# Reordered tail of an RWKV and cross-attention kernel: pair 6's value products first, ScalarE normalising one head, the last norm read in PSUM

## The edit

In TensorE's tail, the value products of pair 6 now come ahead of the transposes of pair 7. GpSimd normalises only the first head of the last pair; ScalarE normalises the second, in two activations with the reciprocal as scale, at the head of its tail, and TensorE waits for that on a semaphore of its own. ScalarE's copy out of pair 6's products comes ahead of its copy of pair 7's transposes. In the last layer norm, TensorE waits for the residual sum directly, without the small VectorE copy between; ScalarE's copy of the rows from PSUM to SBUF is gone, and VectorE's statistics and its normalisation read the rows in PSUM.

```diff
--- before.py
+++ after.py
@@ -254,6 +254,7 @@
         max_s = sem("max_s")
         prob_s = sem("prob_s")
         norm_s = sem("norm_s")
+        last_norm_s = sem("last_norm_s")
         turn_s = sem("turn_s")
         probT_s = [sem(f"probT_s{h}") for h in range(2)]
         pv_s = sem("pv_s")
@@ -456,10 +457,10 @@
                 if name == "yst'":
                     rsqrt(mv3[:, :, 1], ve3[:, :], rstd3[:, :], ET, mean3, eps3, rstd3_s, b)
 
-            def normalise(b, p):
+            def normalise(section, b, p):
 
                 pool.wait_ge(rden_s, NP * b + (p + 1))
-                for h in range(2):
+                for h in range(1 if (section, p) == ("last", NP - 1) else 2):
                     x = prob[:, p % 2, h, :, :]
                     r = rden[:, p % 2, h, :].rearrange("p (i o) -> p i o", o=1).to_broadcast([P, ET, E])
                     pool.tensor_tensor(x, x, r, ALU.mult).then_inc(norm_s, 1)
@@ -486,7 +487,7 @@
                             for name in stages(section, p, w):
                                 stage(section, b, name)
                         if w == "norm":
-                            normalise(b, p)
+                            normalise(section, b, p)
                     if p == 4:
                         keep_z(section, b)
                     if p == 6 and section != "last":
@@ -678,11 +679,20 @@
 
             act.wait_ge(wv_lo_s, 2)
 
+            def normalise_last():
+
+                act.wait_ge(rden_s, NP * B)
+                par = (NP - 1) % 2
+                for it in range(ET):
+                    last = act.activation(prob[:, par, 1, it, :], prob[:, par, 1, it, :], ACT.Copy,
+                                          scale=rden[:, par, 1, it:it + 1])
+                last.then_inc(last_norm_s, 1)
+
             def tail():
+                normalise_last()
+                attended("tail", B - 1, NP - 2)
                 turned(B - 1, NP - 1)
-                attended("tail", B - 1, NP - 2)
                 attended("tail", B - 1, NP - 1)
-                stage("tail", B, "YT'")
 
             run_steps(act, step, tail)
 
@@ -873,16 +883,23 @@
                 ps, free = scratch(section, b, "Y'")
                 dve.wait_ge(zres_s, b)
                 dve.tensor_tensor(y_sb[:, :], ps[:, 0:E], zres[:, :], ALU.add).then_inc(free, 1)
+                if section == "tail":
+                    return
                 dve.wait_ge(free, use(section, "Y'", b)[2] + 1)
 
                 dve.tensor_copy(carrier[:, 1:2], carrier[:, 0:1]).then_inc(y_s, 1)
 
             def finish(section, b):
 
-                bank, _, before = use(section, "YT'", b)
-                dve.wait_ge(scr_free[bank], before + 1)
+                bank, ready, before = use(section, "YT'", b)
+                if section == "tail":
+                    dve.wait_ge(scr_ready, ready)
+                    rows = scr[bank][:, 0:E].rearrange("p (t n) -> p t n", t=ET)
+                else:
+                    dve.wait_ge(scr_free[bank], before + 1)
+                    rows = yn
                 for t in range(ET):
-                    last = dve.bn_stats(st3[:, t, :], yn[:, t, :])
+                    last = dve.bn_stats(st3[:, t, :], rows[:, t, :])
                     last.then_inc(stats3, 1)
                 wait_apart(stats3, 2 * b)
                 for t in range(ET):
@@ -891,8 +908,11 @@
 
             def finish_normed(section, b):
                 dve.wait_ge(rstd3_s, b)
+                rows = yn
+                if section == "tail":
+                    rows = scr[use(section, "YT'", b)[0]][:, 0:E].rearrange("p (t n) -> p t n", t=ET)
                 for t in range(ET):
-                    last = dve.tensor_scalar(yn[:, t, :], yn[:, t, :], mv3[:, t, 0:1], rstd3[:, t:t + 1],
+                    last = dve.tensor_scalar(yn[:, t, :], rows[:, t, :], mv3[:, t, 0:1], rstd3[:, t:t + 1],
                                              ALU.subtract, ALU.mult)
                 last.then_inc(yn_s, 1)
 
@@ -1168,7 +1188,10 @@
 
             def turn_probs(first, b, p):
                 for h in range(2):
-                    pe.wait_ge(norm_s, 16 * b + (2 * p + h + 1))
+                    if h == 1 and isinstance(b, int) and NP * b + p == NP * B - 1:
+                        pe.wait_ge(last_norm_s, 1)
+                    else:
+                        pe.wait_ge(norm_s, 16 * b + (2 * p + h + 1))
                     if not first:
 
                         pe.wait_ge(probT_s[h], NP * b + p)
@@ -1258,12 +1281,13 @@
                     read(section, b, f"V{p // 4}1")
 
             def tail():
+                attend(False, B - 1, NP - 2)
                 turn_probs(False, B - 1, NP - 1)
-                attend(False, B - 1, NP - 2)
                 output("tail", B, range(NP - 2))
                 attend(False, B - 1, NP - 1)
                 output("tail", B, range(NP - 2, NP))
-                output_to_rows("tail", B)
+                read("tail", B, "Y'")
+                turn(scratch("tail", B, "YT'"), y_sb).then_inc(scr_ready, 1)
                 output_turned("tail", B)
 
             pe.wait_ge(setup, START_STEPS)
```

## The computation

```python
score = jnp.einsum('bndi,bndj->bnij', rq, k) * SCALE
prob = jax.nn.softmax(score, axis=-1)
attn_vec = jnp.einsum('bnij,bndj->bndi', prob, v)
attn_vec = attn_vec.reshape(bsz, N_HEAD * D_HEAD, qlen)
attn_out = jnp.einsum('od,bdl->bol', Wo, attn_vec) + bo[None, :, None]
x = attn_out + z1ss
m = jnp.mean(x, axis=1, keepdims=True)
var = jnp.var(x, axis=1, keepdims=True)
return (x - m) * jax.lax.rsqrt(var + LN_EPS)
```

## Baseline

| What | Value |
|---|---|
| Time, median of 3 runs | 590.37 us (590.06 to 593.02) |
| Time of the profiled execution | 589.66 us |
| Span of the profiled execution | 587.9 us |
| TensorE matmul, busy | 550.4 us (94%) |
| VectorE, busy | 407.6 us (69%) |
| ScalarE, busy | 312.5 us (53%) |
| GpSimd, busy | 305.1 us (52%) |
| Granted TensorE clock, mean | 0.978 |
| VectorE's copy of pair 6's second head into `probT`, in the tail | 571.83 us, for 0.66 us |
| Last copy into `o_sb`, ahead of the last store | 585.40 us, for 0.42 us |

### Profiler output for the unedited kernel

One profiled execution on the slowest core, in us unless ns is written; L12 is line 12 of the kernel. 1 busy time (PEld: TensorE's weight loads), 2 busy tenths in 40 slices (PEclk: granted clock), 3 DMA queues, 4 the chain that ended last, 5 costly groups with the idle time before them and its releaser, 6 DMA issues.

```text
span 587.9 us, 12648 instructions
## 1 busy us (share of the span) xinstructions
PE 550.4 (94%) x4434; PEld 459.1 (78%) x4434; DVE 407.6 (69%) x899; ACT 312.5 (53%) x980; POOL 305.1 (52%) x319
## 2 busy tenths in 40 slices
PE   8979799989999999989999899989999899999995
PEld 7968688867887788867888688867888677778763
DVE  3556976797778577886779577886779567644552
ACT  1314246753675537663575536664475556655661
POOL 3362565374736576374745566464845555342441
PEclk9979979999999899999999899999999899999999
DMA  7900000000000000000000000000000000000000
GB/s 275 409 6 1 10 1 1 3 9 10 3 1 1 28 0 0 0 0 27 0 0 0 27 0 0 0 0 27 0 0 0 18 1 1 2 11 1 1 1 18
DMA packets 6077, 13.11 MB, mean 22 GB/s; under 512 B 992, under 2 KB 4640, under 8 KB 5280
## 3 DMA queue, kind: packets, MB, share of 16 engines
q1 hardware_dynamic: 6048, 12.72, 6.0%
HBM read 11.67 MB, written 1.05 MB: 22 GB/s over the span
## 4 chain that ended last, share of the span: by engine, by line
PE 61%; DVE 16%; ACT 12%; issue 6%; POOL 4%; POOLq 0%; DVEq 0%; ACTq 0%
PE qk_ps L1138 7%; PE s_ps L1164 6%; PE qk_ps L1139 6%; ACT prob L597 6%; PE t_ps L1177 6%; PE o_ps L1189 6%; PE scr L1020 5%; PE scr L1013 5%; PE scr L1152 4%; PE scr L1198 4%; DVE states L776 4%; PE o_ps L1273 3%; DVE nmax L861 2%; POOL hrstd L447 2%; ACT chain L566 2%
## 5 line engine op out<-in xcount | busy, mean ns | idle before, releaser
L465 POOL TENSOR_TENSOR prob<-prob,rden 128x512 f32<-128x512 f32 x128 | 138.5, 1104 | 100.2 <-DVE rden L869 100.2
L597 ACT ACTIVATE prob<-s_ps,nmax 128x256 f32<-128x256 f32 x256 | 119.5, 478 | 95.3 <-DVE nmax L861 95.3
L861 DVE TENSOR_REDUCE nmax<-s_ps 128x2 f32<-128x512 f32 x128 | 81.9, 680 | 33.9 <-PE s_ps L1164 33.9
L1138 PE MATMUL qk_ps<-z_sb,wqk_sb 128*128 128x128 f32 x512 | 103.1, 283 | 1.0 <-DVE z_sb L848 1.0
L1139 PE MATMUL qk_ps<-u_sb,wqk_sb 128*128 128x128 f32 x512 | 100.0, 277 | 0.0
L1138 PEld LDWEIGHTS qk_ps<-z_sb,wqk_sb 128*128 128x128 f32 x512 | 79.0, 194 | 5.4 <-issue 1.2
L424 POOL TENSOR_TENSOR chain<-states,kr_sb 128x512 f32<-128x512 f32 x32 | 45.6, 1437 | 69.6 <-DVE states L776 69.6
L1139 PEld LDWEIGHTS qk_ps<-u_sb,wqk_sb 128*128 128x128 f32 x512 | 78.7, 194 | 0.0
L1177 PE MATMUL t_ps<-ident,prob 128*128 128x128 f32 x512 | 68.0, 275 | 2.9 <-POOL prob L465 2.9
L1189 PE MATMUL o_ps<-probT,v_sb 128*64 128x256 f32 x512 | 69.4, 392 | 0.0
L1177 PEld LDWEIGHTS t_ps<-ident,prob 128*128 128x128 f32 x512 | 58.0, 142 | 8.1 <-POOL prob L465 5.2
(11 more groups left out here) (140 smaller groups left out, 1069.4 us busy)
## 6 DMA issues: line engine op xcount, KB each, us to landing
l0w_sb<-in_l0w SPq DMA_DIRECT2D x2, 1024.0 KB, 6.5
wqk_sb<-in_wqkv SPq DMA_DIRECT2D x1, 2048.0 KB, 12.6
wqk_sb<-in_winj SPq DMA_DIRECT2D x1, 2048.0 KB, 17.0
x_sb<-in_x SPq DMA_DIRECT2D x8, 128.0 KB, 2.3
u_in<-in_ctx_in SPq DMA_DIRECT2D x8, 128.0 KB, 2.1
prob<-in_wqkv SPq DMA_DIRECT2D x1, 1024.0 KB, 19.5
probT<-in_winj SPq DMA_DIRECT2D x1, 1024.0 KB, 21.4
out_z<-o_sb SPq DMA_DIRECT2D x8, 128.0 KB, 1.7
```

Source lines behind the costliest of these rows:

```text
L465: pool.tensor_tensor(x, x, r, ALU.mult).then_inc(norm_s, 1)
L597: last = act.activation(prob[:, par, h, it, :], s_ps[h][:, it, :], ACT.Exp, bias=nmax[:, par, h, it:it + 1], accum_out=prob_sum[:, par, h, ...
L861: dve.tensor_reduce(nmax[:, p % 2, h, :], s_ps[h][:, :, :], AX.X, ALU.max, negate=True).then_inc(max_s, 1)
L1138: pe.matmul(dst, wqk_sb[:, 0, lt, o], z_sb[:, lt * P:(lt + 1) * P], start=True, stop=False)
```

## A guess before measuring

A single chain in the tail, about 572 to 586 us, was taken to set the end; 1.35 + 0.2 + 0.4 - 0.1 = 1.85 us saved gave 588.5 us, range 587.5 to 590.2.

## Timing with the edit

New time over old: 0.9952, so close to no change.

The changed kernel takes 588.39 us, median of 7 runs (586.97 to 588.86), against 590.39 us for the kernel before in its 7 runs (589.95 to 593.02). The ratio is 0.9952, 95% interval 0.9933 to 0.9971: 2.0 us faster by the medians.

What follows compares the result with a forecast made beforehand.

Steps and rivals of the forecast that it cites:

- Projection starts earlier (products in the wait, ScalarE's head): Tail: pair 6's products fill TensorE's wait, eight transposes take 0.87 us, projection starts about 574.4 instead of 575.76, 1.35 us earlier.
- From the projection to the residual add, "as it was": TensorE's tail behind the projection's start: claimed to stay as it was, so no gain counted.
- Small VectorE copy and its hand-over: Last norm, behind the projection: the small copy and hand-over go, about 0.2 us gained.
- ScalarE's copy of the rows and its hand-over: Last norm, behind the projection: ScalarE's copy of 0.39 us goes with its hand-over, about 0.4 us gained.
- Statistics and normalisation that read PSUM: Last norm on VectorE: 0.1 us given back for reading PSUM; statistics took 0.50 us before the change.
- ScalarE's two passes: ScalarE's tail: two passes over 128x256 for the second head, 0.41 us each from 572.47, ending about 573.3 us.
- The way to a slower kernel that the forecast named: Tail: long scaled passes and PSUM reads delay the second head's transposes; chain grows over 2 us, to about 592.5 us.

## Looking back

### Why the prediction was right, and which terms were off

**The main cause.** The kernel became faster because, at the end of the program, pair 6's value products (1.0 us) now run while TensorE used to stand waiting for GpSimd's normalisation of the last pair (0.75 us ahead of the first head's transposes and 0.34 us ahead of the second's). Times are counted here from VectorE's last reciprocal, up to which all the programs do the same work. With that reordering alone (TensorE's, and that of ScalarE's copies to match), the residual add came 7.84 us after the last reciprocal, against 9.04 us before and 7.83 us with the whole change: 1.2 us, and all that the change gains on the way to the residual add. This is read from one trace of each kernel; the total with the reordering alone, 589.26 us against 589.85, is not clear of no change (interval of the ratio 0.9964 to 1.0002). The shorter last norm is the second part: alone it took 0.48 us out of the stretch from the residual add to the last copy (4.14 against 4.62 us).

**The sum.** The prediction took a sum of 1.85 us off the time before and forecast 588.5 us; the kernel took 588.39 us. The way was right: a shorter chain at the end, and no wait for either normalised head. But that the medians agree to 0.1 us is luck: in the traces the stretch from the last reciprocal to the last copy became only 1.43 us shorter, and the rest of the 2.0 us by the medians isn't in the tail of these traces.

| Term of the prediction | Forecast | Measured in the trace |
|---|---|---|
| Projection starts earlier (products in the wait, ScalarE's head) | 1.35 us | 1.01 us |
| From the projection to the residual add, "as it was" | 0 | 0.20 us |
| Small VectorE copy and its hand-over | 0.2 us | 0.19 us |
| ScalarE's copy of the rows and its hand-over | 0.4 us | 0.41 us |
| Statistics and normalisation that read PSUM | -0.1 us | -0.13 us |
| Last transposes at the halved clock | not listed | -0.25 us |
| Sum | 1.85 us | 1.43 us |

**The largest term, 1.35 us, came out at 1.01.** The prediction let pair 6's products end 1.06 us after VectorE's copy of their inputs, and took the eight transposes behind them for 0.87 us. The trace shows 0.14 us between the copy and the products, 1.08 us of products and 1.02 us of transposes, 0.31 us more in all. In part another miss made up for that: the prediction said that what follows stays as it was, but the projection ran 0.2 us shorter in the chain (2.59 against 2.79 us), and the 0.39 us pause that stood ahead of its first weight load is gone from the timeline. Both are so with the reordering alone too; what made the pause isn't shown.

**The forecast put two changes into one term, and one of them was worth nothing beside the other.** It said that neither the head that GpSimd normalises nor the one that ScalarE does would be waited for. That is so, but ScalarE's part wasn't needed for it. With the order alone GpSimd did both heads in 2.04 us, ended 0.37 us after the first head's transposes had begun, and the eight transposes ran through in 1.09 us. ScalarE's head alone, with the old order, gained 0.56 us up to the residual add; on top of the new order it gained 0.01 us. The second head's wait (the stop of 0.58 us between the two heads' weight loads) is what both remove, and the order removes the first head's as well.

**ScalarE's two passes took longer than forecast, and that cost nothing.** The prediction gave them 0.41 us each, as ScalarE's copy out of PSUM took; from SBUF, with a scale, one took 537 ns and both together 0.94 us. They ended at 573.66 us, while the products of pair 6 ran until 574.11. The way to a slower kernel that the forecast named, passes so long that the second head's transposes wait, did not come about.

**What the forecast had not listed: the clock.** TensorE is idle from the transposes to rows to the transposes back. In the profiled execution of the changed kernel the granted clock fell from 1.00 to 0.50 (from 2.4 to 1.2 GHz) 2.1 us into this idle time, and the last two transposes took 0.70 us in the chain instead of 0.45. With nine matmuls put into the gap the clock stayed at 1.00, and they took 0.45 us. It isn't tied to the change: in the one trace of each kernel the clock also fell with ScalarE's head alone, where TensorE's last part is as before, and it didn't fall ahead of these transposes in the kernel before or with the new last norm alone. What decides it isn't shown. The Trainium skill, "TensorE: Matmul & The Clock Gate", section "HAM oscillation — how this bites in real kernels", says that gaps in which TensorE waits let its clock drop, so that the next matmuls start at half speed; the trace agrees where it fell (0.50). After idle times of 2.75 to 3.04 us it had fallen in three of the five executions without the added matmuls, and not in the other two.

**The normalisation that reads PSUM is dearer, as forecast.** The forecast gave back 0.1 us for it; it cost 0.13. One `tensor_scalar` of 128x128 took 405 ns from PSUM against 345 ns from SBUF, and there are two; the statistics, which read the same PSUM rows, took 290 against 286 ns. The Trainium skill, "VectorE: DVE Perf Modes", section "Why PSUM operands drop a tier", says that any operand in PSUM caps an fp32 operation at the slowest, 1x, mode; the 60 ns more of the `tensor_scalar` agree in direction, and no run here shows the reason. The copy that this saved was 384 ns and its hand-over.

**From 1.43 us in the tail to 2.0 us in the medians.** Up to the last reciprocal the programs do the same work, but in the six traces it began between 570.49 us (the new last norm alone) and 574.79 us (the reordering alone), against 571.74 us in the kernel before. The shift is there early: the reciprocal that begins at 95.66 us in the kernel before began 1.36 us sooner in the earliest of these executions and 3.06 us later in the latest, and at the last reciprocal the shifts were 1.25 and 3.05 us. The granted clock differs in the same stretch: from 70 to 80 us it was 1.00 in the earliest and 0.69 in the kernel before, from 10 to 20 us 0.83 in the latest and 1.00 in the kernel before. The medians of seven carry this scatter. For the change's own share: the two profiled executions (mean granted clock 0.978 before, 0.976 after) had their clock fall in the same stretches up to the tail, and the last fall came 2.8 us earlier after the change; so executions of the kernel before are compared with those after whose mean is about 0.002 lower. After the change they took 587.0 to 587.2 us (0.984) and 588.4 to 588.9 us (0.976 or 0.977), against 588.4 to 588.7 us (0.986) and 589.7 to 590.2 us (0.977 or 0.978) before: 1.3 to 1.5 us, which agrees with the tail. The median of the 31 further executions of the kernel before, 589.85 us, is 1.46 us above the changed kernel's. So about 1.4 us is the change's by the traces; that the other half microsecond is the mix of executions is argued from these numbers, not shown by an experiment.

### What to carry to other kernels

When an engine at the end of a program waits for another, look first for work of its own, later in its order, whose inputs are there already: here, moving 1.0 us of matmuls into the wait gained 1.2 us, and halving the other engine's work on top of that gained 0.01 us. Two changes that remove the same wait don't add up (0.56 us and 1.20 us alone, 1.21 us together), so cost them one at a time from the trace. For effects of a quarter of a per cent, measure in the traces from the last point up to which both programs do the same work, since the totals can move by more than the effect.

### What the runs showed of the hardware

- The start of the same instruction, after 570 us of the same work, moved by 4.3 us between executions, from 570.49 us at a mean granted clock of 0.986 to 574.79 us at 0.973; the shift against the kernel before was there within the first 99 us.
- A last idle time of TensorE of about 3 us halved the clock in three executions (2.75, 3.03 and 3.03 us idle) and left it at full speed through the work that followed in two (2.75 and 3.04 us); with matmuls added, so that 0.74 us were left, it stayed at full speed too. Where it fell, it did so 1.3 to 2.1 us into the idle time. Two transposes of 128x128 cost 0.25 us more at the lower level.
- ScalarE's Copy with a scale per partition, 128x256 from SBUF to SBUF, took 532 to 537 ns; its plain Copy of that size from PSUM took 0.38 to 0.41 us. VectorE's `tensor_scalar` of 128x128 took 405 ns from PSUM and 345 ns from SBUF, its `bn_stats` of the same size 290 and 286 ns.
